# Middle batches of an attention stage rolled from straight-line code into a hardware loop

**Profile.** One profiled execution on the slowest core, in us unless ns is written; L12 is line 12 of the kernel. 1 busy time (PEld: TensorE's weight loads), 2 busy tenths in 40 slices (PEclk: granted clock), 3 DMA queues, 4 the chain that ended last, 5 costly groups with the idle time before them and its releaser, 6 DMA issues. The chain is left out here.

```text
span 2443.8 us, 45745 instructions
## 1 busy us (share of the span) xinstructions
PE 2164.3 (89%) x16782; PEld 1614.0 (66%) x16782; DVE 1926.6 (79%) x2720; ACT 1305.7 (53%) x1503; POOL 979.0 (40%) x959
## 2 busy tenths in 40 slices
PE   2599999975999999999999999998399299999997
PEld 1355555544666666666666666665276299999997
DVE  6478777764988888888898888887265399999996
ACT  3233333326766766666676666663155266666663
POOL 2122222213233433333343333331236377777776
PEclk8799999988999999999999999998699599999999
DMA  5333334345666666656666656652311677777773
GB/s 143 97 145 123 147 121 163 121 137 135 173 162 156 153 166 161 157 150 162 168 151 166 158 149 160 154 147 63 105 35 70 194 201 220 223 222 221 210 220 91
DMA packets 372081, 372.90 MB, mean 153 GB/s; under 512 B 75771, under 2 KB 335611, under 8 KB 371899
## 3 DMA queue, kind: packets, MB, share of 16 engines
q1 hardware_dynamic: 345080, 350.49, 50.4%
q0 software_dynamic: 22624, 20.26, 4.7%
q10 hardware_dynamic: 4224, 0.07, 0.1%
HBM read 221.23 MB, written 83.40 MB: 125 GB/s over the span
## 5 line engine op out<-in xcount | busy, mean ns | idle before, releaser
L920 ACT ACTIVATE att_prob<-att_ps_s 128x1024 f32<-128x1024 f32 x256 | 255.9, 1023 | 335.4 <-DVE att_prob L1030 264.1
L1009 DVE SCALAR_TENSOR_TENSOR att_prob<-att_ps_g,att_prob 128x512 f32<-128x512 f32 x512 | 328.4, 682 | 86.9 <-PE att_ps_g L1143 84.2
L470 DVE TENSOR_REDUCE prj_top<-prj_ps_s 128x2 f32<-128x1024 f32 x256 | 301.0, 1217 | 97.2 <-PE prj_ps_s L582 97.2
L853 POOL TENSOR_TENSOR att_dist<-att_cm,centre 128x256 f32<-128x256 f32 x128 | 89.1, 715 | 607.5 <-DVE att_turn L996 373.2
L1157 PE MATMUL att_ps_v<-att_prob,att_v 128*64 128x256 f32 x2048 | 282.8, 398 | 3.7 <-DVE att_acc L1018 3.7
L1143 PEld LDWEIGHTS att_ps_g<-att_wide,att_raw 64*128 64x128 f32 x4096 | 271.3, 189 | 14.2
L1143 PE MATMUL att_ps_g<-att_wide,att_raw 64*128 64x128 f32 x4096 | 272.4, 273 | 0.0
L1123 PE MATMUL att_ps_s<-att_q,att_k 64*128 64x256 f32 x2048 | 264.6, 378 | 0.0
L1030 DVE TENSOR_TENSOR att_prob<-att_prob 128x1024 f32<-128x1024 f32 x192 | 244.0, 1271 | 0.0
L1807 ACT ACTIVATE ex_hid<-ex_ps_h,ex_b 128x256 f32<-128x256 f32 x312 | 148.1, 475 | 172.9 <-PE ex_ps_h L1875 158.7
L1768 POOL TENSOR_TENSOR ex_w_lo<-ex_w,ex_w_hi 128x2048 fp32r<-128x2048 f32 x39 | 201.2, 5158 | 30.8 <-ACT ex_w_hi L1813 30.8
(11 more groups left out here) (270 smaller groups left out, 4970.0 us busy)
## 6 DMA issues: line engine op xcount, KB each, us to landing
ex_w<-in_w SPq DMA_DIRECT2D x78, 1024.0 KB, 5.4
att_raw<-att_feat SPq DMA_DIRECT2D x512, 128.0 KB, 3.3
att_k<-k_rows SPq DMA_DIRECT2D x64, 512.0 KB, 6.7
att_v<-v_rows SPq DMA_DIRECT2D x64, 512.0 KB, 5.9
q_rows<-prj_q_full SPq DMA_DIRECT2D x32, 512.0 KB, 2.7
k_rows<-prj_k_full SPq DMA_DIRECT2D x32, 512.0 KB, 3.5
v_rows<-prj_v_full SPq DMA_DIRECT2D x32, 512.0 KB, 4.4
att_q<-q_rows SPq DMA_DIRECT2D x16, 1024.0 KB
```

The lines of the kernel that those rows point to most:

```text
L470: nc.vector.tensor_reduce(top[s.i][:, t, 2 * s.j:2 * s.j + 2], ps_s[t % 2][:], op=ALU.max, axis=AX).then_inc(max_done, 1)
L920: nc.scalar.activation(out, ps_s[q % 2][:].rearrange("p e (a s) -> p e a s", a=2), ACT.Exp).then_inc(exp_done, 1)
L1009: nc.vector.scalar_tensor_tensor(out=p, in0=ps_g[:, e, :].rearrange("p (h n) -> p h n", h=H), scalar=GEO_MIN, in1=p, op0=ALU.max, op1=ALU. ...
```

**Old kernel.**

- time, median of 3 runs: 2441.64 us (2438.54 to 2445.45)
- profiled execution: 2445.45 us, span 2443.8 us
- instructions: 45745
- busy, share of span: TensorE 89%, VectorE 79%, ScalarE 53%, GpSimd 40%
- mean granted TensorE clock: 0.956
- q8 instruction: 1.65 MB, 0.3% of the 16 DMA engines' span

**Computes.**

```python
def _L0_xattn_ref(queries, keys, values, boxes, Wq, bq, Wk, bk, Wv, bv, Wo, bo, Wg, bg):
    emb = box_relational_embedding(boxes)          # log distances of box centres and sizes, sin and cos at 2 frequencies
    g = relu(einsum('bnmd,hd->bhnm', emb, Wg) + bg)
    q, k, v = heads(queries @ Wq.T + bq), heads(keys @ Wk.T + bk), heads(values @ Wv.T + bv)   # 16 heads of 64
    a = einsum('bhqd,bhkd->bhqk', q, k) / sqrt(64)
    mn = softmax(log(clip(g, 1e-06)) + a, axis=-1)
    out = einsum('bhqk,bhkd->bqhd', mn, v).reshape(b, nq, 1024)
    return out @ Wo.T + bo

x = x + tanh(g_xattn[0]) * _L0_xattn_ref(layernorm(x), ctx, ctx, boxes, ...)     # x, ctx: (8, 512, 256) f32
x = x + tanh(g_ffn[0]) * _L0_ffn_ref(layernorm(x), ...)                          # 8 experts, top 2, hidden 1024
```

**Patch.** The attention stage's 64 units are no longer all emitted as straight-line code. The first batch and the last are; the six between them are one body of eight units in a hardware loop over b, on all five instruction streams. Inside it, b is a register: waits whose value depends on b compare with a register value, and addresses that depend on b are computed at run time. A semaphore `relay`, that nobody waits on, is incremented by an instruction of its own after some waits, so that a wait against a register has an instruction to sit on: on the SyncE queue only where the value is a register's, on GpSimd and VectorE in the straight-line copies too. The computation is unchanged.

```diff
--- before.py
+++ after.py
@@ -668,7 +668,7 @@
 
         sem = m.sem
         pro_in, pro_pool, pro_dve, pro_act, pro_pe = (sem(n) for n in ("pro_in", "pro_pool", "pro_dve", "pro_act", "pro_pe"))
-        x_in, raw_in = sem("x_in"), sem("raw_in")
+        x_in, raw_in, relay = (sem(n) for n in ("x_in", "raw_in", "relay"))
         q_in, k_in, v_in, z_in, c_in, y_in = ([sem(f"{n}{i}") for i in range(2)] for n in ("q_in", "k_in", "v_in", "z_in", "c_in", "y_in"))
         delta, clipped, logs, turned, fracs, mags, sines = (
             sem(n) for n in ("delta", "clipped", "logs", "turned", "fracs", "mags", "sines"))
@@ -693,18 +693,24 @@
                 return Unit(b, at % 8 // 4, at % 4)
 
             def exists(self):
-                return 0 <= self.b < B
+                return not isinstance(self.b, int) or 0 <= self.b < B
 
             def loads(self, each):
 
                 return self.b * (4 * each) + (4 * self.half + self.w) // 2 * each + each
 
-        def every_unit(step):
-
-            for b in range(B):
+        def every_unit(eng, step):
+
+            for half in range(2):
+                for w in range(NB):
+                    step(Unit(0, half, w))
+            with eng.Fori(1, B - 1) as b:
                 for half in range(2):
                     for w in range(NB):
                         step(Unit(b, half, w))
+            for half in range(2):
+                for w in range(NB):
+                    step(Unit(B - 1, half, w))
 
         def queries(c, e):
 
@@ -717,6 +723,8 @@
             def after(s, value):
 
                 wait(sp, s, value)
+                if not isinstance(value, int):
+                    sp.sem_inc(relay, 1)
 
             sp.dma_start(wo_sb[:], wo.rearrange("(j p) d -> p j d", p=P)).then_inc(pro_in, 16)
             sp.dma_start(bias_row[:], bo.partition_broadcast(P)).then_inc(pro_in, 16)
@@ -815,7 +823,7 @@
                 if u.w == 2 and u.plus(-4).exists():
                     load_rows(u.r - 1)
 
-            every_unit(step)
+            every_unit(sp, step)
             store_rows(final.r - 1)
             load_rows(final.r)
             store_rows(final.r)
@@ -846,13 +854,16 @@
             def distances(u):
 
                 pool.wait_ge(c_in[u.i], u.loads(32))
+                pool.sem_inc(relay, 1)
                 wait(pool, fracs, u.n - 1)
+                pool.sem_inc(relay, 1)
                 d = dist[u.i]
                 for c in range(2):
                     cols = centre[:, bass.ds(u.r * QB, QB), c].unsqueeze(2).to_broadcast([P, QB, P])
                     last = nc.gpsimd.tensor_tensor(d[:, c], cm[u.i][:, c, :].unsqueeze(1).to_broadcast([P, QB, P]), cols, ALU.subtract)
                 last.then_inc(delta, 1)
                 pool.wait_ge(delta, u.n * 3 + 1)
+                pool.sem_inc(relay, 1)
                 for c in range(2):
                     cols = inv_size[:, bass.ds(u.r * QB, QB), c].unsqueeze(2).to_broadcast([P, QB, P])
                     last = nc.gpsimd.tensor_tensor(d[:, c], d[:, c], cols, ALU.mult)
@@ -893,7 +907,7 @@
                 if u.w == 3 and u.plus(-4).exists():
                     add_bias(u.r - 1)
 
-            every_unit(step)
+            every_unit(pool, step)
             gather_sums(final.r)
             spread_reciprocals(final.r)
             add_bias(final.r)
@@ -947,7 +961,7 @@
                     exponential(nxt, 1)
                     exponential(nxt, 2)
 
-            every_unit(step)
+            every_unit(act, step)
 
         @block.vector
         def _(dve):
@@ -1026,6 +1040,7 @@
                     dve.wait_ge(pv_done, (u.n - 1) * QUADS + (q + 1))
                 else:
                     dve.wait_ge(tallied, u.r * TALLIED + ((u.w - 2) * QUADS + (q + 1)))
+                dve.sem_inc(relay, 1)
                 at, p = prob[2 * u.half][:, 4 * q:4 * q + 4, :], prob[u.p][:, 4 * q:4 * q + 4, :]
                 nc.vector.tensor_tensor(at, p, at, ALU.add).then_inc(tallied, 1)
 
@@ -1083,7 +1098,7 @@
                 if third.exists():
                     clip(third)
 
-            every_unit(step)
+            every_unit(dve, step)
             for q in range(QUADS):
                 accumulate(final, q)
                 tally_up(final, q)
@@ -1215,7 +1230,7 @@
                             pe.wait_ge(normed, r * 4 + c)
                         broadcast(r, c)
 
-            every_unit(step)
+            every_unit(pe, step)
             for q in range(QUADS):
                 values(final, q)
             pe.wait_ge(normed, final.r * 4)
```

**Effect.** Change in run time: +1.3%.

| | before | after |
|---|---|---|
| time, median | 2440.09 us (2435.66 to 2445.45, 4 runs) | 2472.97 us (2470.97 to 2474.34, 4 runs) |
| profiled execution, span | 2443.8 us | 2463.8 us |
| instructions executed | 45745 | 49155 |

The ratio is 1.0133, 95% interval 1.011 to 1.0155: the looped attention stage costs 33 us. The profiled execution after took 2465.41 us, less than any of the four timed, and the one before, 2445.45 us, is the slowest of its four, so the rows show about 20 of the 33 us.

The account below looks back on a forecast made before the run. The prediction took TensorE to set the attention stage's pace, busy 871.9 of 900 us. It summed 2441.6 + 10 (VectorE's empty instructions) + 2 (jumps) = 2453.6 us and predicted 2453 us, range 2437 to 2498 us.

Parts of the forecast that it names:

- The five jumps back add about 2 us: Attention loop: the jumps at the ends of passes add about 2 us in all, as a rough guess.
- Little can come back from fewer instructions: Attention stage: fewer instructions to fetch, but TensorE is idle only 28.1 us of a 900 us stretch, so little gain.
- 10 us for the empty instructions on VectorE: Attention tallies: up to 0.22 us each, 42 us of VectorE's time for 192; a quarter, 10 us, reaches TensorE.
- TensorE's queue should hide its own register work: Attention loop: register work on TensorE's own instruction queue should stay hidden; no time was added for it.
- The large loss that the prediction named as a risk: Attention on TensorE: three unhidden register waits per quarter unit, 0.2 us together, would cost 38 us, giving about 2490 us.
- its extra instructions: Attention, SyncE queue: an empty instruction ahead of several queue steps, listed among what is added, with no size given.

**Why the direction was right and the size too small.**

**The outcome and its main cause.** The looped attention stage made the kernel 1.33% slower (1.011 to 1.0155), 33 us, where the prediction had added up 12 us. The main cause is TensorE's jump back: at the end of each pass it waits while the start of the body is fetched again. In the kernel after, five such waits made 16.0 us, and the half clock behind four of them made the next unit longer by 7.5 us in all. With TensorE's stream alone looped the kernel took 2462.3 us against 2439.2, 23 us more, 16.9 us of them in five waits that nothing but its own instruction stream ended, and the instruction queue carried 113 packets instead of 101. With TensorE's loop taken out of the kernel after, 18 us came back. The second part is the SyncE queue: looped alone it cost 14 us (1.0036 to 1.0083), because with register work between its DMA issues it is late for the move of the sines, on which TensorE's geometry step waits. 23 and 14 make 37, both together 33. In the profiled execution after, the waits for that move are only 0.8 us longer than before (13.5 and 12.7 us), so the queue's share there rests on the times and not on a row.

**"The five jumps back add about 2 us" was the step that failed most.** It was a guess at 0.4 us a jump. Five jumps cost 16.0 us of idle TensorE in the kernel after, 2.7 to 3.8 us each, and then TensorE ran at the half clock: 0.50 granted from 847 to 850 us, after the 3.64 us of idle time that ended at 845.72. The loops that the kernel already had looked like evidence for cheap jumps, and there they are cheap; their bodies are shorter. Bodies of 428 and 1018 TensorE instructions (experts and projections) jump back with no issue wait, the attention's has about 2710, and when the expert loop's body was lengthened to 2132 its two jumps stalled for 3.90 and 3.99 us. The Trainium skill, "Runtime: NRT & Kernel Launch", section "Instruction fetch mechanics", gives TensorE room for 2048 instructions, fetched in blocks of 16 KiB; the four bodies lie on either side of that figure, and the q8 packets are of 16 KiB. The same section of the Trainium skill says that a taken branch whose target lies outside a window of two such blocks, 512 instructions, has to fetch it by DMA first. The refetch agrees; the window does not, as the body of 1018 is longer than that and jumps without a wait.

**"Little can come back from fewer instructions" held, but the sign was missed.** The prediction expected fewer instructions to be fetched. The looped code is fetched in every pass, and the instruction queue carried more, 1.87 MB against 1.65 MB. A body that does not fit saves no fetching.

**"10 us for the empty instructions on VectorE" was wrong.** These are instructions that only increment a semaphore, put ahead of each tally so that a register wait has an instruction to sit on. With all streams straight-line and these instructions kept, the kernel took 2442.36 us, a ratio of 1.0011 (0.9999 to 1.0023). The prediction charged 0.22 us for each of 192, and took a quarter of that to reach TensorE. The 0.22 us came from a step of the expert stage in which the second instruction reads what the first wrote. In the attention a tally in the loop starts 0.07 us before its predecessor ends, as without the instruction (0.08 us).

**"TensorE's queue should hide its own register work" was right.** With TensorE's stream alone looped, 21 of the 48 units in the loop last as long as before within 0.03 us, register waits and all; with every stream straight-line and only the empty instructions added it is 23 of the 48. Inside a pass TensorE's matmuls show no issue wait; those stand at the jumps. The large loss that the prediction named as a risk, 38 us from this register work, did not come; a loss of nearly that size came from elsewhere. That the stated range reached up to the measured 2473 us is therefore luck: it was stretched for a cost that is not there.

**The SyncE queue was left out of the sum.** The prediction named its extra instructions and gave them no term. The queue is on the path in the units of the last key window of each half (w=3): TensorE starts their geometry as soon as the moved sines land. Before, in one such unit, the queue had only 0.44 us in hand (key load issued by 888.28 us, sines ready at 888.72 us). Register work adds about 0.2 us between two issues (0.26 us apart instead of 0.04 us), over a row of issues. With the queue alone looped the move started 0.17 to 1.9 us after the sines in these units (0.03 us before, in eleven of twelve), and TensorE waited 21.9 us for such moves from 600 to 1700 us instead of 12.7.

**VectorE's own jumps cost only where TensorE does not stall.** With only TensorE straight-line, VectorE showed 15.0 us of issue waits at its five jumps, TensorE waited 7.1 us for VectorE's products instead of 1.6 us, and the first unit of the passes took 8.1 us more in all. That is about half of the 16 us that this kernel loses, so its time (ratio 1.0059) and that of the queue alone looped (also 1.0059) agree in size and not in cause. In the kernel after they fall into TensorE's longer stall: after the fifth jump, with no half clock, the unit took 22.2 us as before.

**Fewer jumps.** With two batches in each pass there are two jumps, and TensorE's issue waits fell to 6.4 us in two; the time was 20 us over that of before. Two fifths of TensorE's 23 us and the queue's 14 us would make 23 us, without overlap.

**What to carry to other kernels.**

Before rolling a stream into a loop, count the instructions of its body for each engine and compare with bodies in the same trace that jump without an issue wait; here TensorE's body of 1018 did and its bodies of 2132 and 2710 were fetched again at each jump, with a stall. When an engine's stall is taken away, look whether another's was hidden under it, as VectorE's was here. Then find the queue or engine that issues a transfer just in time, and weigh the register work between its issues against the slack of that one step, not against its mean idle time. Two changes with the same ratio need not have the same cause: lay the units of the two traces side by side. Many waits against register values on an engine that computes may cost nothing, as on TensorE here.

**What the runs showed of the hardware that was not expected.**

- A stall of 3 to 4 us on TensorE can cost more than itself: the granted clock was 1.00 before it and 0.50 from 847 to 850 us behind it. The unit behind took 1.6 to 2.7 us more in the four passes where that happened, and no more in the fifth, where the clock stayed at 1.00.
- VectorE stalls at jumps too, for 1.3 to 2.9 us and then for about 1 us again, with a body of about 340 instructions; its bodies of 168 and 39 in the projections and experts show no such wait.
- An issue on the SyncE queue with a register wait and a run-time address stands 0.26 us behind the last one, with constants 0.04 us.
